# A software pipeline whose norms lag two groups at first and three afterwards

**Trace summary.** The page is one execution under the profiler, slowest core; times in us unless marked ns, Lnnn a source line. Parts: engine busy times, 40 slices in busy tenths (PEclk is TensorE's granted clock), DMA queues, the critical chain, the costliest instruction groups (busy, mean ns, idle before and its releaser), DMA issues.

```text
span 371.5 us, 11068 instructions
## 1 busy us (share of the span) xinstructions
PE 350.3 (94%) x3254; PEld 233.4 (63%) x3254; DVE 244.4 (66%) x698; ACT 238.9 (64%) x402; POOL 214.7 (58%) x205
## 2 busy tenths in 40 slices
PE   2389999999999999999998999999999999999996
PEld 0368888787888888899996444444444444444442
DVE  4888888888888856799856545455554545555442
ACT  1998999898989893488889444444344443444430
POOL 0689999999999998210303535444443444434430
PEclk9999999999999999999999999999999999999999
DMA  7353343344333114000000365566655576656722
GB/s 231 124 163 116 123 159 113 113 116 153 126 113 113 57 38 189 2 2 4 2 4 2 113 223 184 197 188 226 217 183 195 195 226 204 193 190 203 226 113 113
DMA packets 26450, 50.64 MB, mean 136 GB/s; under 512 B 1728, under 2 KB 1856, under 8 KB 26432
## 3 DMA queue, kind: packets, MB, share of 16 engines
q1 hardware_dynamic: 26432, 50.40, 41.4%
HBM read 33.62 MB, written 16.78 MB: 136 GB/s over the span
## 4 chain that ended last, share of the span: by engine, by line
PE 91%; ACT 3%; DMA 2%; DVE 2%; issue 1%; SPq 0%; ACTq 0%; DVEq 0%
PE gram L1006 11%; PE gram L1008 11%; PE gram L1007 11%; PE gram L909 10%; PE bank L873 8%; PE gram L916 6%; PE gram L914 6%; PE cross L911 4%; PE own_bank L1008 4%; PE own_bank L1006 4%; PE own_bank L1007 4%; DMA x_ring<-in_x_dram 2%; PE bank L937 2%; PE bank L938 2%; PE bank L939 2%; PE small L892 2%
## 5 line engine op out<-in xcount | busy, mean ns | idle before, releaser
L335 POOL TENSOR_TENSOR parts<-wide,parts 128x512 f32 x64 | 74.0, 1159 | 101.7 <-ACT parts L413 101.7
L413 ACT ACTIVATE parts<-wide 128x512 f32 (+1 forms) x64 | 40.4, 634 | 85.4 <-DVE wide L823 85.4
L315 POOL TENSOR_TENSOR parts<-wide,parts 128x512 f32 (+1 forms) x64 | 75.4, 1182 | 4.1 <-ACT parts L376 4.1
L834 DVE SCALAR_TENSOR_TENSOR h_ring<-gram,out_scale,x_ring 128x512 f32<-128x512 f32 x48 | 36.0, 751 | 63.4 <-PE gram L1008 63.4
L909 PE MATMUL gram<-parts 128*128 (+4 forms) x256 | 76.5, 300 | 0.0
L310 POOL TENSOR_TENSOR squares_lo<-squares 128x512 f16<-128x512 f32 x64 | 68.0, 1062 | 11.2 <-ACT squares L370 11.2
L1006 PE MATMUL gram<-an_hi,parts 128*128 128x512 f16 x192 | 72.8, 379 | 1.5 <-ACT parts L409 1.5
L1008 PE MATMUL gram<-an_lo,parts 128*128 128x512 f16 x192 | 72.8, 379 | 0.0
L1007 PE MATMUL gram<-an_hi,parts 128*128 128x512 f16 x192 | 72.8, 379 | 0.0
L911 PE MATMUL cross<-parts 128*128 (+1 forms) x256 | 56.1, 219 | 0.0
L362 ACT ACTIVATE h_ring<-x_ring,shift,inv 128x512 f32<-128x512 f32 x64 | 51.2, 799 | 3.7 <-DVE shift L553 3.7
(11 more groups left out here) (149 smaller groups left out, 683.9 us busy)
## 6 DMA issues: line engine op xcount, KB each, us to landing
x_ring<-in_x_dram SPq DMA_DIRECT2D x63, 512.0 KB, 3.9
out_dram<-h_ring SPq DMA_DIRECT2D x31, 512.0 KB, 3.0
x_ring<-in_x_dram SPq DMA_DIRECT2D x2, 256.0 KB, 2.7
out_dram<-h_ring SPq DMA_DIRECT2D x2, 256.0 KB, 2.1
w<-in_adj_dram SPq DMA_DIRECT2D x1, 64.0 KB, 6.1
bias_t<-in_L_gnn_bias_dram SPq DMA_DIRECT2D x1, 0.5 KB, 6.4
```

Of the source, the lines that this page charges most:

```text
L315: nc.gpsimd.tensor_tensor(parts[:, b, 1, :], wide[:, k], parts[:, b, 0, :], ALU.subtract).then_inc(lo_ready, 1)
L335: nc.gpsimd.tensor_tensor(parts[:, b, 1, :], wide[:, k], parts[:, b, 0, :], ALU.subtract).then_inc(xw_lo, 1)
```

**Starting point.**

| | before |
|---|---|
| median of 3 runs (lowest to highest) | 374.11 us (373.03 to 375.49) |
| time of the profiled execution | 373.27 us |
| its span | 371.5 us |
| PE busy | 350.3 us (94%) |
| PEld busy | 233.4 us (63%) |
| DVE busy | 244.4 us (66%) |
| ACT busy | 238.9 us (64%) |
| POOL busy | 214.7 us (58%) |
| granted TensorE clock | 1.0 |

**Task.**

```python
h = jnp.maximum(_layernorm(x, axis=-1), 0.0)          # over the 512 nodes
xn = jnp.transpose(h, (2, 0, 1))                      # node, batch, row
x_norm = xn / jnp.maximum(jnp.linalg.norm(xn, axis=-1, keepdims=True), 1e-12)
mean_sim = jnp.einsum('nbl,mbl->nm', x_norm, x_norm) / B
# for each node the k = 153 most similar others are kept, the rest set to 0: A
deg = A.sum(axis=0)
An = dinv[:, None] * A * dinv[None, :]                # dinv = rsqrt(deg)
xw = jnp.einsum('nbl,lo->nbo', xn, weight)
out = jnp.einsum('sd,sbl->dbl', An, xw) + bias
return x + jnp.transpose(out, (1, 2, 0))
```

**Change tried.** Groups 0, 1 and 2 are rooted in steps 2, 3 and 4, step 5 roots variances only, and group g from 3 on is rooted in step g + 3 as before. Broadcast, unit vectors, low parts and gram steps follow one and two steps behind the rooting. In step 0 VectorE finishes the inverse root and the shift before the statistics of group 1; in steps 1 and 2 it does the second statistics pass after them. In steps 1 to 4 ScalarE takes the root after the first square, not before it. GpSimd computes the norms of the first three groups, and the chain at the end those of the others. TensorE gets four matmuls with zeros in step 2. More steps are written out ahead of each loop, up to 8 or 9 (not shown).

```diff
+    SHORT = 4
...
-        all_guess = own_bank[:, N // 2:N].rearrange("p (g k) -> p g k", g=NG)
-        all_inv = own_bank[:, 0:N // 2].rearrange("p (g k) -> p g k", g=NG)
-        all_power = power[:, LEAD:LEAD + NG, 0:G * NC]
-        all_norm = node_norm[:].rearrange("p (g j) c -> p g (j c)", j=G)
+        LATER = NG - SHORT + 1
+        all_guess = own_bank[:, N // 2:N // 2 + LATER * G * NC].rearrange("p (g k) -> p g k", g=LATER)
+        all_inv = own_bank[:, 0:LATER * G * NC].rearrange("p (g k) -> p g k", g=LATER)
+        all_power = power[:, SHORT + 2:LEAD + NG, 0:G * NC]
+        all_norm = node_norm[:, (SHORT - 1) * G:].rearrange("p (g j) c -> p g (j c)", j=G)
...
+        def rooted_group(i):
+
+            if 2 <= i <= SHORT:
+                return i - 2
+            return i - LEAD if SHORT + 2 <= i < NG + LEAD else None
+
+        def root_step(g):
+
+            return g + 2 if g + 2 <= SHORT else g + LEAD
...
             def first_half(q, i):
+                g = rooted_group(i - 1)
                 for j in range(G):
...
-                    if 0 <= i - 4 < NG:
-                        b, k = (q - 4) * G + j, ((i - 4) * G + j) % 4
+                    if g is not None:
+                        b, k = (q - i + g) * G + j, (g * G + j) % 4
                         pool.wait_ge(hi_ready, b + 1)
                         nc.gpsimd.tensor_tensor(parts[:, b, 1, :], wide[:, k], parts[:, b, 0, :],
                                                 ALU.subtract).then_inc(lo_ready, 1)
...
+                if i - 1 <= SHORT and g is not None:
+                    pool.wait_ge(inv_ready, q)
+                    nc.gpsimd.tensor_tensor(node_norm[:, g * G:(g + 1) * G, :].rearrange("p b c -> p (b c)"),
+                                            power[:, i - 1, 0:G * NC], inv[:, (i - 1) % NS, 0:G * NC],
+                                            ALU.mult).then_inc(first_norms, 1)
...
 
                 def hi_part(j):
-                    b = (q - 4) * G + j
+                    b = (q - i + old) * G + j
                     act.wait_ge(wide_ready, b + 1)
-                    nc.scalar.activation(parts[:, b, 0, :], wide[:, ((i - 4) * G + j) % 4],
+                    nc.scalar.activation(parts[:, b, 0, :], wide[:, (old * G + j) % 4],
...
-                new, old = 0 <= i - 1 < NG, 0 <= i - 4 < NG
+                new, old = 0 <= i - 1 < NG, rooted_group(i - 1)
+                def take_root():
+                    act.wait_ge(power_ready, q + 1)
+                    nc.scalar.activation(root[:, i % 2], power[:, q], ACT.Sqrt).then_inc(root_ready, 1)
+
+                late = 1 <= i <= 4
                 if new:
                     relu(0)
-                if i < NG + LEAD:
-                    act.wait_ge(power_ready, q + 1)
-                    nc.scalar.activation(root[:, i % 2], power[:, q], ACT.Sqrt).then_inc(root_ready, 1)
+                if i < NG + LEAD and not late:
+                    take_root()
                 if new:
                     square(0)
+                if late:
+                    take_root()
+                if new:
                     relu(1)
-                if old:
+                if old is not None:
                     hi_part(0)
                 if new:
                     square(1)
-                if old:
+                if old is not None:
                     hi_part(1)
 
-            for q in range(5):
...
             act.wait_ge(norm_kept, 1)
+            act.wait_ge(first_norms, SHORT - 1)
             act.wait_ge(lower_full, 2)
...
 
+                g, scaled_group = rooted_group(i), rooted_group(i - 1)
+
                 def unit_vectors(j):
-                    b, u = (q - 4) * G + j, (i - 4) % NS
+                    b, u = (q - i + scaled_group) * G + j, scaled_group % NS
                     dve.wait_ge(bcast_ready, b + 1)
-                    if i - 4 >= 2:
+                    if scaled_group >= 2:
                         dve.wait_ge(lo_ready, b - 3)
                     nc.vector.scalar_tensor_tensor(out=wide[:, (u * G + j) % 4], in0=h_ring[:, u, j], scalar=XN_SCALE,
...
                     dve.wait_ge(mean_ready, q + 1)
                     add_eps = nc.vector.tensor_scalar_add(power[:, q, var_cols], mean_var[:, i % 4, :, 1], EPS)
-                if LEAD <= i < NG + LEAD:
-
-                    dve.wait_ge(summed, (q - LEAD + 1) * G)
+                if g is not None:
+
+                    dve.wait_ge(summed, (q - i + g + 1) * G)
                     if i == NG + LEAD - 1:
                         nc.vector.reduce_max(w_t[:, 1:2], small[:, P:2 * P], AX_X).then_inc(w_max_ready, 1)
                     nc.vector.tensor_scalar_max(power[:, q, 0:G * NC], small[:, 0:G * NC],
                                                 1e-24).then_inc(power_ready, 1)
                 elif live:
                     add_eps.then_inc(power_ready, 1)
-                if i + 1 < NG:
+                undivided = i <= 2
+                if 1 <= i and i + 1 < NG:
                     bn_stats(q + 1, i + 1, 0)
                 if live:
                     dve.wait_ge(root_ready, q + 1)
                     newton[0]()
-                if i + 1 < NG:
+                if not undivided and i + 1 < NG:
                     bn_stats(q + 1, i + 1, 1).then_inc(stats_ready, 1)
                 if live:
                     newton[1]()
-                if i >= LEAD + 1:
+                if scaled_group is not None:
                     unit_vectors(0)
                 if live:
                     newton[2]()
-                if i >= LEAD + 1:
+                if scaled_group is not None:
                     unit_vectors(1)
+                if NS <= i - 2 < NS + SHORT - 1:
+                    dve.wait_ge(first_norms, i - 1 - NS)
                 if live:
                     newton[3]().then_inc(inv_ready, 1)
-                if i + 1 < NG:
+                if not undivided and i + 1 < NG:
                     dve.wait_ge(stats_ready, q + 2)
                 if live:
                     dve.wait_ge(inv_ready, q + 1)
...
                     nc.vector.scalar_tensor_tensor(out=shift[:, i % NS], in0=mean_var[:, i % 4, :, 0], scalar=-1.0,
                                                    in1=inv[:, i % NS, var_cols], op0=ALU.mult,
                                                    op1=ALU.mult).then_inc(ln_ready, 1)
+                if i == 0:
+                    bn_stats(q + 1, i + 1, 0)
+                if undivided:
+                    bn_stats(q + 1, i + 1, 1).then_inc(stats_ready, 1)
+                    dve.wait_ge(stats_ready, q + 2)
                 if i + 1 < NG:
...
+                scaled_group, gram_group = rooted_group(i - 1), rooted_group(i - 2)
+
                 def broadcast(j):
 
-                    b, r = (q - 4) * G + j, (i - 1) % NS
+                    b, r = (q - i + scaled_group) * G + j, (i - 1) % NS
                     if j == 0:
                         pe.wait_ge(inv_ready, q)
-                    if i - 4 >= 1:
+                    if scaled_group >= 1:
                         pe.wait_ge(wide_ready, b - 1)
...
                     if j == 0 and i - 2 >= 1:
-                        pe.wait_ge(power_ready, q - 2 + LEAD)
+                        pe.wait_ge(power_ready, q - i + root_step(i - 3) + 1)
...
                 for j in range(G):
-                    if 0 <= i - 4 < NG:
+                    if scaled_group is not None:
                         broadcast(j)
                 for j in range(G):
                     if 0 <= i - 2 < NG:
                         sum_squares(j)
-                    if 0 <= i - 5 < NG:
-                        gram_step((q - 5) * G + j, i - 5 == NG - 1 and j == G - 1)
+                    if i - 2 < 1:
+                        add_zeros(2)
+                    if gram_group is not None:
+                        gram_step((q - i + gram_group) * G + j, gram_group == NG - 1 and j == G - 1)
...
+            def add_zeros(count):
+                for k in range(count):
+                    nc.tensor.matmul(gram[k % 3][:], zeros[:, 0:P], zeros[:], start=False, stop=False,
+                                     skip_group_check=True)
```

More of the change, by code:

```diff
@@ L189, in adaptive_gcn_block @@
         norm_kept = sem("norm_kept")
+        first_norms = sem("first_norms")
         h_ready = sem("h_ready")
@@ L316, in first_half @@
                                                 ALU.subtract).then_inc(lo_ready, 1)
-            for q in range(1, 5):
+                if i - 1 <= SHORT and g is not None:
[3 more added lines that the diff above has]
+                                            ALU.mult).then_inc(first_norms, 1)
+            for q in range(1, 9):
                 first_half(q, q)
-            with pool.Fori(5, 30, 4) as q:
-                for i in range(5, 9):
-                    first_half(q + (i - 5), i)
+            with pool.Fori(9, 30, 4) as q:
+                for i in range(9, 13):
+                    first_half(q + (i - 9), i)
```

(32 more changed lines are left out.)

**Effect.** The kernel now needs 1.2% more time.

| | before | after |
|---|---|---|
| median (lowest to highest), 6 runs each | 373.57 us (372.76 to 375.49) | 378.53 us (377.04 to 379.28) |
| ratio after / before, 95% interval | | 1.0117 (1.0095 to 1.0139) |
| span of the profiled execution | 371.5 us | 376.5 us |
| PE busy / DVE / ACT / POOL | 350.3 / 244.4 / 238.9 / 214.7 us | 353.7 / 244.0 / 239.3 / 215.3 us |

A forecast was written before the change was run, and what follows sets the result against it. GpSimd's gapless first stage was taken as the bound: 2.5 us gained by earlier subtractions, against 0.4 us for three products, so 374.1 - 2.1 = 372.0 us, range 370.2 to 373.9.

The forecast's parts named there:

- GpSimd paces the first stage, and what follows moves with its end: First 145 us: GpSimd, slightly slower than TensorE, runs almost gaplessly; the change is worth what it brings forward of that stretch.
- The first shift comes at about 6.5 us instead of 9.04, and later groups keep about 2 us: VectorE at the start: group 0's shift at about 6.5 us; group 1 gains about 1.5 us, later groups about 2.
- The low parts of group 0 come one step sooner and fill gaps, so that eight subtractions are done at 19.4 us: GpSimd, 10.79 to 20.70 us: early low parts fill idle time; eight subtractions done at 19.4 us, not 21.9, gaining 2.5.
- Three products on GpSimd cost 0.4 us: GpSimd, first three groups' norms: three small products, priced by no row, taken as 0.4 us against the gain.
- The step without norms costs nothing: Step 5 carries no norms, so from group 3 on the order is the old one; no cost was counted.
- The lead that was to stay behind it: From group 3 on, after step 5: the lead of 2.1 us over the kernel before was to stay.
- The rival named: VectorE waits in step 2 for group 0's sums, GpSimd starves at step 6 or 7: 375.5 us; no chance of its own.

The follow-up runs named there:

- one short group: The changed kernel with the lag of two for group 0 alone, and step 3 as the step without norms: 374.04 us, ratio 1.0016.

**Why the prediction was wrong.**

The forecast was 372.0 us, 2.1 us less than before; the kernel took 5.0 us more.

**The cause.** Rooting three groups one after the other with a lag of two costs the time: with the lag of three put back and all else of the change kept, the kernel took 373.58 us, as before (ratio 0.999), where the whole change took 378.53 us. With a lag of two, the root of step i needs the sums of the squares of group i - 2, and these are still being made in step i - 1 and summed in step i itself. VectorE waited for them 0.59, 1.18 and 4.37 us in steps 2, 3 and 4, where it did not wait before. The same root serves the variances of the newest group, so the next group's h and squares wait as well, and so do the unit vectors that VectorE has behind the wait in its order, with their high and low parts: GpSimd, which paces this stage, had gaps of 9.79 us instead of 2.64. With three groups of lag the sums have a whole step to arrive.

**Why step 4 was the worst.** TensorE takes its instructions in order: the broadcast, the first batch's sum, a gram step, the second batch's sum. The gram step took 2.5 us (21.39 to 23.88), because its matmuls ran at the lower level: those of 384 columns followed each other at 0.32 us (22.20 to 22.52), which is 384 columns at 1.2 GHz, and later at 0.16 us (24.41 to 24.57), which is 2.4 GHz; the next gram step, at the higher level, took 1.4 us (24.14 to 25.50). In the five microseconds before (15 to 20), TensorE was busy for 2.07 us. The granted clock of the windows stands at 1.00 throughout, so here the spacing of the matmuls shows the level and that column does not. In the kernel before, the first gram step also ran at the lower level for most of its time (0.32 us from one matmul of 384 columns to the next), and cost VectorE no wait, as no root of that step needed the sum behind it: the low level makes the wait longer (by 1.1 us as an estimate, 2.5 less 1.4), the short lag makes it a wait. With both sums ahead of the gram steps in steps 3 and 4 the wait in step 4 fell from 4.37 to 1.99 us and the time from 378.53 to 375.48 us, so this place in the order made 2.4 us of the 5.0 by the wait (the medians differ by 3.0, of which 0.7 us may be an earlier second load, as in the profile). The Trainium skill, page "TensorE: Matmul & The Clock Gate", section "What's actually happening", gives the same two levels. The same page of the Trainium skill, section "Step-by-step: what each phase is for", says that matmuls stay in program order; this trace agrees, the second sum starting at 23.93 us, right behind the last matmul of the gram step. What is left is, as far as the trace shows it, the loop from one inverse root through the broadcast to the sums and to the next root: with ScalarE's and GpSimd's squares ahead too, VectorE still waited 1.84 us in step 4, behind a broadcast of 1.97 us, and the kernel took 375.12 us. No run took this last part away, so what carries the 1.3 us that are left (375.12 us beside 373.85 for the kernel before) is read from the trace and not shown by a change; the three products on GpSimd are up to 0.5 us of it.

Point by point:

- *GpSimd paces the first stage, and what follows moves with its end.* Right. In seven changed kernels start, gaps and added products on GpSimd, set against the kernel before, give the end of its gapless stretch within 0.2 us, and from there to the end all eight take 226.8 to 226.9 us.
- *The first shift comes at about 6.5 us instead of 9.04, and later groups keep about 2 us.* The first half was right: the shift was computed at 6.38 us and GpSimd started 2.65 us sooner. The second half was mis-sized. The order alone, with the lag of three, took 373.58 us beside 373.85 for the kernel before, nothing clear of noise, and it was worth 1.2 us (372.70 beside 373.87) when ScalarE took the root ahead of the first square again. With the late root the lead belongs to one square: the second batch of group 0 stands in ScalarE's order behind the root for group 1, which waits for the second load and its statistics (ScalarE waited 1.78 us, GpSimd's second gap was 2.32 us). With the late root VectorE's reciprocals waited 2.8 us for it in the first 36 us, with the early one 1.4 us. How much of the 0.9 us between the two is the root's place stays open: the intervals of the ratios (0.9975 to 1.0005, 0.9952 to 0.9988) overlap, and in the profiles the second load came 1.1 us later in the one with the late root; counted from that load on, the two profiles would give the root's place 0.7 us.
- *The low parts of group 0 come one step sooner and fill gaps, so that eight subtractions are done at 19.4 us.* This is the step that failed. The eighth ended at 22.54 us (21.43 + 1.11), and the next four took until 30.4 us (29.26 + 1.12), where before they had ended at 26.0 us. The prediction moved the low parts forward, but kept the pace of the other instructions: its forecast put the wait for the sums in steps 3 and 4 at nothing, and it was 5.55 us there.
- *Three products on GpSimd cost 0.4 us.* Right: 0.16 us each, 0.48 us.
- *The step without norms costs nothing.* Nearly right, as far as the runs show it: with one short group such a step is still there and the kernel took 374.04 us (ratio 1.0016); in the changed kernel a gap of 0.40 us on GpSimd follows it. The lead that was to stay behind it was never there.
- *The rival named: VectorE waits in step 2 for the sums of group 0, 375.5 us.* The mechanism was the true one, in the wrong step: 0.59 us in step 2, and 5.55 us in steps 3 and 4. It was priced at 1.4 us; the whole is 5.0.

**What to carry to other kernels.**

Before a stage of a software pipeline is drawn one step nearer to its source, walk the loop that this closes, from one result to the next of the same kind, through every engine that takes its instructions in order, with the slot in which each partial result is produced. Here it ran root, broadcast, sums, root, with a gram step inside it. A lag that looks like idle time can be the slack that keeps such a loop open. And where one operation serves two consumers (here one root for the variances of the newest group and the norms of an old one), the later of the two inputs delays both. A start that is earlier by 2.65 us is worth only what the engine that paces the stage keeps of it: sum its start and its gaps, not the first event.

**What the runs showed of the hardware.**

The second load of the input came at quite different times with the same instructions ahead of it: VectorE's first statistics of group 1, which wait for it, began between 6.93 and 8.37 us over the profiles in which they waited, and at 6.59 us without a wait in one. A difference of under a microsecond at the start of two profiles can be that alone.

The three products of 128x8 elements on GpSimd are recorded at 0.20 us each but push the next instruction by 0.16 us; a subtraction of 128x512 is recorded at 1.03 to 1.09 us for the squares and at 1.14 to 1.22 us for the unit vectors, over the eight profiles.
